# A new order of all engines' work, with more products of zeros on TensorE in the head, in a language-model tower

### Which function is being tuned?

```python
h = tok(x, t0, t1, t2, w0, w1, w2)            # three tables by range of id, each projected to 256
h = h + attn(layernorm(h), wq, bq, wk, bk, wv, bv, wp, bp)
h = h + ffn(layernorm(h), W_r, W_k, W_v, mu_r, mu_k)

def attn(x):                                  # 512 tokens, 256 channels, 16 heads of 16
    q, k, v = heads(wq, bq), heads(wk, bk), heads(wv, bv)
    q, k = rope(q), rope(k)
    att = softmax(where(causal, q @ k.T / sqrt(16), -inf))
    return (att @ v) @ wp.T + bp

def ffn(x):
    x_prev = shift_by_one_token(x)
    xr, xk = mu_r * x + (1 - mu_r) * x_prev, mu_k * x + (1 - mu_k) * x_prev
    return sigmoid(xr @ W_r.T) * (square(relu(xk @ W_k.T)) @ W_v.T)
```

### What was edited?

Only `ORDER` changes: the lists of all five queues are written anew. TensorE's head (before the units of group 0) gets 25 groups of products of zeros in place of 6, with 54 products in place of 11. Some units move to another engine (n11.0 and n11.1 change places between ScalarE and VectorE, add1.0 goes from GpSimd to VectorE, and others later). The load of the remaining weights comes before that of the rotary table. In the middle the order differs in small exchanges and in the PSUM buffers; in the tail two groups of products of zeros stay before the last products and three stand behind them. The head and the tail of the lists:

```diff
     "sp": (
-        "loadqkv.0 loadrope.0 loadrest.0 sh0.0 neg.0 sl0.0 mh.0 ml.0 sl1.0 sh1.0 mh.1 ml.1 yo.0 mh.2 ml.2 sl0.1 sh0.1 "
+        "loadqkv.0 loadrest.0 loadrope.0 sh0.0 neg.0 sl0.0 sh1.0 mh.0 ml.0 sl1.0 mh.1 ml.1 yo.0 mh.2 ml.2 sh0.1 sl0.1 yo.1 "
...
     "pe": (
-        "warm.0 fill23.0@1 fill4.0@2 fill8.0@3 fill17.0@1 E0.0@B E1.0@C h0.0@A E2.0@B E3.0@A h1.0@A E0.1@B x0.0@A E1.1@L "
-        "v0.0@C E2.1@B x1.0@A R0.0@C E3.1@L I0.0@L E0.2@B h0.1@C bias.0@A h1.1@A E1.2@C R1.0@B v1.0@A I1.0@L E3.2@B h0.2@C "
-        "x0.1@A x1.1@L E2.2@B M0.0@C M1.0@B M2.0@A h1.2@L M3.0@C M4.0@A fill25.0@1 M5.0@C fill21.0@3 M0.1@B T.0@C R0.1@A "
...
-        "z0.2@L V1.15 V2.15 V3.15 Y.15@B z1.2@C fill5.16@1 Z1.3@A fill4.16@1 fill2.16@2 p0.3@B fill0.16@1 p1.3@L r0.2@B r1.2@L "
-        "z0.3@A z1.3@C fill1.16@3 k0.2@B r0.3@A k1.2@B r1.3@C k0.3@L o0.2@A k1.3@L o1.2@B o0.3@A o1.3@B "
+        "fill17.0@1 fill6.0@3 fill18.0@1 fill28.0@3 warm.0 fill10.0@2 fill13.0@3 fill5.0@1 fill23.0@1 E0.0@L fill8.0@3 E1.0@C "
+        "h0.0@L E2.0@C fill27.0@3 fill1.0@2 E3.0@L h1.0@B fill12.0@2 x0.0@L E1.1@B fill11.0@3 fill4.0@2 fill7.0@3 E0.1@A "
+        "v0.0@L x1.0@C fill26.0@3 fill19.0@3 E2.1@B R0.0@L I0.0@C bias.0@A E3.1@B h0.1@L E0.2@A h1.1@B v1.0@C R1.0@B E3.2@C "
+        "E1.2@L I1.0@A h0.2@C x0.1@B x1.1@L fill32.0@1 E2.2@C fill29.0@2 M0.0@A M2.0@B M1.0@C h1.2@L M3.0@A M4.0@C fill3.0@1 "
+        "fill25.0@1 fill9.0@2 M5.0@A M0.1@B fill31.0@3 T.0@C R0.1@A M1.1@C I0.1@L U0.0@A M2.1@B fill21.0@3 M3.1@C U1.0@A "
+        "v0.1@B M4.1@A v1.1@L U2.0@B M5.1@C M0.2@A fill30.0@2 U3.0@B T.1@C R1.1@L M1.2@B U4.0@A M2.2@C V0.0 U0.1@A U5.0@B V1.0 "
...
+        "U1.15@A U2.15@B V1.14 V2.14 V3.14 Z0.3@L U4.15@C U3.15@A U5.15@B V0.15 z0.2@A Y.14@L V1.15 V2.15 V3.15 Y.15@B z1.2@L "
+        "Z1.3@C fill4.16@1 p0.3@B p1.3@A r0.2@C r1.2@L fill2.16@2 z0.3@B z1.3@L k0.2@A r0.3@C k1.2@B r1.3@L k0.3@A o0.2@C "
+        "k1.3@B o1.2@A o0.3@B o1.3@C fill0.16@1 fill5.16@1 fill1.16@3 "
...
     "act": (
-        "E1.0 E0.0 h0.0 E2.0 E3.0 wqkv.0 h1.0 x0.0 E0.1 n11.0 E1.1 E2.1 x1.0 v0.0 E3.1 hi0.0 th0.0 wrest.0 tl0.0 h0.1 "
-        "E0.2 h1.1 E1.2 n10.1 v1.0 E3.2 h0.2 x0.1 x1.1 E2.2 hi1.0 h1.2 th1.0 T.0 U0.0 U1.0 tl1.0 v0.1 v1.1 U2.0 hi0.1 "
+        "E0.0 E1.0 h0.0 E2.0 E3.0 wqkv.0 h1.0 E1.1 x0.0 E0.1 v0.0 x1.0 wrest.0 E2.1 E3.1 hi0.0 th0.0 E0.2 h0.1 h1.1 v1.0 E3.2 "
+        "n10.1 E1.2 tl0.0 n11.1 h0.2 x0.1 x1.1 E2.2 hi1.0 th1.0 tl1.0 h1.2 T.0 U0.0 U1.0 v0.1 v1.1 U2.0 hi0.1 T.1 U3.0 n10.2 "
...
     "dve": (
-        "idx.0 kset.0 cast.0 s10.0 n10.0 wqkv.0 s11.0 x0.0 x1.0 vset.0 R0.0 I0.0 add0.0 bias.0 lo0.0 s10.1 s11.1 R1.0 "
-        "I1.0 n11.1 wrest.0 x0.1 x1.1 M0.0 M1.0 M2.0 M3.0 M4.0 M5.0 T.0 M0.1 R0.1 M1.1 M2.1 I0.1 s10.2 M3.1 M4.1 M5.1 "
+        "idx.0 kset.0 s10.0 n10.0 wqkv.0 s11.0 x0.0 n11.0 x1.0 cast.0 R0.0 I0.0 add0.0 bias.0 lo0.0 wrest.0 s10.1 s11.1 R1.0 "
+        "I1.0 add1.0 x0.1 x1.1 M0.0 M1.0 M2.0 M3.0 M4.0 M5.0 M0.1 T.0 R0.1 M1.1 M2.1 I0.1 s10.2 M3.1 M4.1 M5.1 M0.2 T.1 vset.0 "
...
     "pool": (
-        "gather0.0 gather1.0 gather2.0 gather3.0 gather0.1 gather1.1 gather2.1 p10.0 gather3.1 gather0.2 p11.0 gather1.2 "
-        "qset.0 gather2.2 gather3.2 hb0.0 hb1.0 hb0.1 hb1.1 p10.1 p11.1 add1.0 gather0.3 gather1.3 lo1.0 wrest.0 D0.0 "
+        "gather0.0 gather1.0 gather2.0 gather3.0 gather1.1 gather0.1 gather2.1 p10.0 p11.0 gather3.1 gather0.2 gather1.2 "
+        "qset.0 gather3.2 hb0.0 hb1.0 gather2.2 hb0.1 p10.1 p11.1 hb1.1 gather0.3 gather1.3 wrest.0 lo1.0 add0.1 p10.2 D0.0 "
...
```

### What did one profiled run look like?

How to read it: one execution, slowest core, us unless ns; L and a number is a source line. 1 busy time by engine, 2 the same in 40 slices (tenths; PEclk the granted TensorE clock), 3 DMA queues, 4 the chain that set the end, 5 groups by cost and what they waited for, 6 DMA issues and landing times.

```text
span 281.2 us, 6014 instructions; the slowest of 8 cores (277.3 to 281.3 us)
## 1 busy us (share of the span) xinstructions
PE 257.6 (92%) x2042; PEld 170.3 (61%) x2042; DVE 216.8 (77%) x547; ACT 167.2 (59%) x262; POOL 169.9 (60%) x211
## 2 busy tenths in 40 slices
PE   8876979999999989999999999999999999978992
PEld 3555658656454554647756856666557667447892
DVE  6362527989889796798899876998994998587955
ACT  1154055414788374686669858447888767843870
POOL 4479248954568657165867258766884684846520
PEclk9999599999999977999999999999999999999998
DMA  4892154124019324213411431543143102000004
GB/s 105 206 274 69 49 138 96 52 89 138 6 41 220 65 85 169 56 42 109 137 25 25 150 111 43 133 131 105 27 157 93 57 28 77 3 1 0 2 7 143
DMA packets 19667, 24.34 MB, mean 87 GB/s; under 512 B 6853, under 2 KB 11030, under 8 KB 19638
## 3 DMA queue, kind: packets, MB, share of 16 engines
q1 hardware_dynamic: 17910, 19.65, 24.2%
q0 software_dynamic: 768, 2.75, 3.8%
q10 hardware_dynamic: 960, 1.57, 2.0%
HBM read 7.18 MB, written 2.20 MB: 33 GB/s over the span
## 4 chain that ended last, share of the span: by engine, by line
PE 61%; DVE 21%; POOL 6%; issue 5%; ACT 5%; ACTq 0%; DVEq 0%; POOLq 0%
PE ps_pv L465 10%; PE ps_L L575 5%; PE ps_L L520 4%; DVE ps_B L859 4%; DVE ps_C L859 3%; PE ps_B L451 3%; PE ps_pv L602 3%; PE ps_A L451 2%; PE ps_C L434 2%; DVE ps_A L859 2%; PE ps_L L533 2%; PE ps_L L586 2%; PE ps_C L498 2%; PE ps_A L498 2%; PE ps_B L434 2%
## 5 line engine op out<-in xcount | busy, mean ns | idle before, releaser
L1014 POOL TENSOR_SCALAR_AFFINE_SELECT probs<-probs 128x512 f32<-128x512 f32 x64 | 41.3, 655 | 46.3 <-ACT probs L653 39.6
L465 PE MATMUL ps_pv<-probs,vx 128*17 128x128 f32 (+3 forms) x512 | 44.3, 449 | 0.3 <-POOL probs L1014 0.2
L859 DVE CUSTOM_DVE_ANT_0 ps_C<-ps_C,cst 128x512 f32<-128x512 f32 (+1 forms) x52 | 31.5, 646 | 4.3 <-PE ps_C L434 4.1
L653 ACT ACTIVATE probs<-ps_A 128x1024 f32<-128x1024 f32 (+2 forms) x34 | 30.1, 885 | 7.9 <-PE ps_A L451 7.6
L653 ACT ACTIVATE probs<-ps_B 128x1024 f32<-128x1024 f32 (+2 forms) x33 | 29.3, 887 | 6.5 <-PE ps_B L451 5.6
L653 ACT ACTIVATE probs<-ps_C 128x1024 f32<-128x1024 f32 (+2 forms) x29 | 25.3, 871 | 10.9 <-PE ps_C L451 7.6
L859 DVE CUSTOM_DVE_ANT_0 ps_B<-ps_B,cst 128x512 f32<-128x512 f32 (+1 forms) x44 | 27.5, 664 | 4.2 <-PE ps_B L434 3.8
L1022 POOL DMA_INDIRECT emb<-in_table,row_id x16 | 16.8, 1050 | 11.0 <-PE ps_B L486 5.1
L465 PEld LDWEIGHTS ps_pv<-probs,vx 128*17 128x17 f32 x512 | 10.4, 97 | 17.7 <-issue 9.1
L859 DVE CUSTOM_DVE_ANT_0 ps_A<-ps_A,cst 128x384 f32<-128x384 f32 (+1 forms) x32 | 19.0, 633 | 2.4 <-PE ps_A L434 2.3
L935 DVE SCALAR_TENSOR_TENSOR rot<-ps_L,bqk,rope 128x512 f32<-128x512 f32 x20 | 14.0, 743 | 5.9 <-PE ps_L L520 4.6
(11 more groups left out here) (357 smaller groups left out, 701.5 us busy)
## 6 DMA issues: line engine op xcount, KB each, us to landing
qs<-qk_hi SPq DMA_DIRECT2D x28, 128.0 KB, 2.6
ks<-qk_hi SPq DMA_DIRECT2D x28, 128.0 KB, 2.8
ks<-qk_lo SPq DMA_DIRECT2D x14, 128.0 KB, 2.6
qs<-qk_lo SPq DMA_DIRECT2D x14, 128.0 KB, 2.6
y<-y_raw SPq DMA_DIRECT2D x48, 32.0 KB
inv_rows<-inv_dram SPq DMA_DIRECT2D x12, 128.0 KB
out_h<-gate SPq DMA_DIRECT2D x6, 256.0 KB, 2.5
probs<-in_w_qkv SPq DMA_DIRECT2D x1, 768.0 KB, 5.7
```

The costliest lines, as they stand in the source:

```text
L465: mm = pe.matmul(ps_pv[32 * hd:32 * hd + D + 1, P * sbk:T], vx[par][:, sbk, HG * g + hd, :], probs[sbk][:, hd % 2, hd // 2, :], start=(sbk ...
L653: act.activation(to, src, ACT.Exp, scale=SCALE).then_inc(emptied[SLOT[item, key]], 1)
L859: dve.tensor_tensor_reduce(out=src, in0=src, in1=mask[:, T - width:T], scale=1.0, scalar=LOWEST, op0=ALU.add, op1=ALU.max, accum_out=rowma ...
L1014: pool.affine_select(out=diag, in_=diag, compare_op=ALU.is_ge, fill=0.0, base=0, pattern=[[0, HG], [1, P]], channel_multiplier=-1).then_in ...
```

### How fast was the old version?

| | |
|---|---|
| time, median of 3 runs | 284.27 us (283.31 to 284.72) |
| profiled execution | 283.73 us, span of its slowest core 281.3 us |
| spans of the 8 cores | 277.3 to 281.3 us |
| granted TensorE clock, mean of a core | 0.973 to 0.999 |
| TensorE busy | 257.6 us (92%) |
| VectorE busy | 216.8 us (77%) |
| ScalarE busy | 167.2 us (59%) |
| GpSimd busy | 169.9 us (60%) |

### What happened to the run time?

New time over old: 1.025, so slower.

The changed kernel took 291.49 us (median of 4 runs, 290.14 to 294.54) beside 284.12 us of the kernel before. The ratio is 1.025, with a 95% interval of 1.019 to 1.030: 7 us slower. In the profiled execution of the changed kernel, the slowest of its four runs, the cores of the second die had a lower clock than those of the first, so cores 0 and 1 of the first die are read here, in every kernel.

The account below looks back on a forecast made before the run. TensorE, busy for 92% of the span, was taken to bound the middle, so changes count mainly at head and tail. Half the head's -5.1 us (-2.6) and -0.3 us for middle and tail gave 281.4 us, range 278.2 to 285.2.

Parts of the forecast that it names:

- a head 5.1 us shorter: Head: sum of -2.9 (clock), -2.9 (bias), -2.0 (VectorE) and +2.7 us (added products); half counted at the end, -2.6 us.
- The clock of the head: Head, 28 to 31 us: products of zeros fill TensorE's idle time; if the clock stays full, 2.9 us come back.
- The cost of the products in TensorE's queue: Head: eight added products ahead of the first transposes cost 1.7 us, and about 1 us more leaks in later.
- The bias earlier: Head: the bias runs before batch 1's token products, which took 2.92 us; counted as 2.9 us less.
- less on VectorE before the first maxima: Head: normalising (1.60) and last weight's split (1.68) leave VectorE's queue, an addition of about 1.3 enters; 2.0 us less.
- The middle as small exchanges: Middle's swapped banks and small exchanges, with fewer products of zeros before the tail's last real ones: -0.3 us together.
- The strongest way to slower: Head: 43 products delay TensorE's transposes and projections some 5 us, low clock moves later; about 286 us. Slower by over 0.5%: 0.15.

### Why was the prediction wrong?

I predicted 281.4 us, mainly from a head 5.1 us shorter of which half would reach the end. The kernel took 291.5 us, 2.5% more than before. The main cause is that the new order starts two of VectorE's instructions while GpSimd is running: a small cast in the head, which took 3.63 us instead of 0.19, and one normalisation of batch 2, which took 4.69 us instead of 0.73. The first waited for a memset on GpSimd: with that memset moved and VectorE's list left alone, the cast took 0.18 us and the kernel 289.0. With the casts put back and the normalisation moved to ScalarE, all else as in the changed kernel, it took 284.7 us beside 285.1 of the kernel before. That GpSimd held the normalisation too is read from the traces, and wasn't tried by moving GpSimd's work.

- **The clock of the head.** The prediction took 2.9 us back from a stretch at half clock, filled by products of zeros. That they keep the clock up was right: from 20 to 40 us the granted clock was 0.83 and 0.91 on cores 0 and 1 before, 1.00 on both as changed, and 0.91 and 0.83 with the added products taken out again. The 2.9 us were too much: without the products VectorE copied the bias 1.5 us earlier on core 1 (34.25 instead of 35.70 us), and the copy out of the first attention group (y of group 0) still came at 74.78 us, where it came at 74.83 with them. So the clock gave back about the 1.5 us that the products cost. What it is worth at the end the runs bound only loosely: without the products 293.5 us (291.4 to 297.6), with them 291.5 us (290.1 to 294.5). By the Trainium skill ("TensorE: Matmul & The Clock Gate", section "Part 1: The HAM clock gate") the clock depends on how busy TensorE is kept; the trace agrees as to the direction.
- **The cost of the products in TensorE's queue.** Said to be 1.7 us ahead of the first transposes; on core 1 these started at 10.14 us instead of 8.29, 1.9 us later, and the first projection 1.3 us later (11.44 instead of 10.16). Right in size.
- **The bias earlier, and less on VectorE before the first maxima.** Said to be worth 2.9 and 2.0 us. On core 1 TensorE did finish the bias at 30.3 us (35.0 before), but VectorE copied it only at 35.70 us (35.01 before; on core 0 36.09, 37.86 before), as it was 3.4 us longer in a cast and had the rotary parts before it. The gain was there to be had: with the casts put back y of group 0 came at 70.5 us, 6.3 us ahead of the kernel before; as changed it came at 74.8, 2.0 us ahead. The step that failed is that every moved instruction was given the duration of its row before, without asking what GpSimd does at its new place. The casts had stood at 8 us, beside GpSimd's gathers; the change put them beside a memset of 3.5 us. The diff showed this move (`cast.0` between `x1.0` and `R0.0`), and the prediction didn't speak of it. The rows that it was priced from held such waits already: the normalisation of batch 1, 1.60 us in the chain, has 0.78 us for the same two halves at 17.82 us; the split of the last weight, 1.68 us, took 0.68 with the casts put back; the two additions of the bias on GpSimd, 3.42 us, took 2.50 there.
- **The middle as small exchanges, -0.3 us with the tail.** This is the step that turned the sign. The normalisation of batch 2 kept its neighbours in VectorE's own list; GpSimd's list changed around it, and a gather, two additions and the triangle cuts ran back to back from 83.3 to 88.15 us beside it, where GpSimd had paused before. TensorE stood still for 3.9 us behind it. Moving it to ScalarE alone gave 289.2 us, a gain that is clear of noise only on top of the casts put back (288.0 us with the casts alone, 284.7 with both). The tail did gain: from the copy out of the last group to the end of the span it took 33.7 us instead of 34.3 on core 1. A second loss in the middle, 3.3 us between y of group 8 and y of group 9 on core 1, comes at least in part from a score product placed ahead of two ready units: TensorE waited 1.6 us on core 1 and 2.6 us on core 0 for the transfer of the maxima there, which it had not waited for on either core before. With that product behind the two units, and the two moves as well, the kernel took 283.4 us, ratio 0.993 (0.989 to 0.998); the rest of that loss isn't explained.
- **The strongest way to slower** was said to be the products of zeros holding up TensorE, 286 us. Slower came true, by another way: with those products out the kernel took 293.5 us, no less than with them. The other part of it, a low-clock stretch that moves to a later place, did come on three of the eight cores: on cores 3, 5 and 7 the clock from 34 to 38 us was 0.50.

### What carries over to other kernels?

Before a VectorE copy, cast or tensor_scalar in SBUF is moved, or anything is moved on GpSimd beside one, look in the trace at what GpSimd runs at that time: a cast of 0.19 us took 3.6 us here, and both lists can cause it. A wait of this kind shows as a long busy time and not as idle time, so compare the shortest and the longest duration of the same instruction (0.40 and 4.05 us here, where the longest was 1.37 before) between two traces. And ask of a row that is to price a move whether it holds such a wait itself. In a tightly filled list, put a unit that waits for a transfer behind the ready ones, as a wait of 2.6 us holds all that stands behind it.

### What did the runs show of the hardware?

- VectorE's normalisation, recorded from 83.62 us, ended its first half 4.05 us later, of which 0.40 us is its own work: it waited out not the one GpSimd instruction that was running but several in a row, with only 0.04 us between a gather and the addition after it. Spans on GpSimd are rough in these profiles, so which of its instructions held it and which let it in isn't sure.
- An instruction with two operands in SBUF waits as well, and whoever begins first keeps its usual time. The low part of the rotated q and k (qk_lo) on VectorE beside GpSimd's two additions of the bias, core 1, in the kernel before and then in the one with the casts put back:
```profile
35.42 1.22 DVE L790 TENSOR_TENSOR qk_lo<-rot,qk_hi 128x1024 fp32r<-128x1024 f32 x1
35.59 3.45 POOL L1052 TENSOR_TENSOR hb<-h,bias_p 128x512 f32<-128x512 f32 x2 [6.06 <-DVE bias_p L909]
...
32.33 2.53 POOL L1052 TENSOR_TENSOR hb<-h,bias_p 128x512 f32<-128x512 f32 x2
32.60 3.34 DVE L790 TENSOR_TENSOR qk_lo<-rot,qk_hi 128x1024 fp32r<-128x1024 f32 x1 [0.71 <-ACT qk_hi L702]
```
  In the first VectorE begins 0.17 us ahead and GpSimd waits; in the second GpSimd begins 0.27 us ahead and VectorE waits for both additions. All 8 cores of both kernels show it.
- Not every VectorE instruction waits. In the kernel before, beside GpSimd's memset of qs (23.16 to 26.69 us on core 1), a subtraction with one operand in PSUM (x_lo) took its usual 0.69 us at 25.52 us and two small memsets 0.11 us each at 26.2 us. VectorE's own memset of ks took 3.47 us beside GpSimd's gathers in both kernels, and the gathers 0.95 us each. Casts of VectorE beside a gather (9.06 to 10.00 us) took 0.19, 0.19 and 0.38 us, so a gather held them by 0.2 us at most.
- The granted clock answered to the holes: with the casts put back but the normalisation still held, it was 0.69 from 76 to 92 us on core 1 after an idle stretch of 3.9 us, where it was 1.00 with both moved. The same idle stretch left 0.92 there in the changed kernel, so its length alone doesn't tell what it costs.
